# Last stage of a graph network with expert layer: where h plus beta is added to the normalised rows

### What is the reference?

```python
def _layernorm(x, axis=-1, eps=1e-05): ...

    def _L0_ffn_ref(x, gate_w, gate_b, w1, b1, w2, b2, gamma, beta):
        ...
        moe = jnp.sum(topk_w[..., None] * sel, axis=2)
        y = x + moe
        mu = jnp.mean(y, axis=-1, keepdims=True)
        var = jnp.var(y, axis=-1, keepdims=True)
        return (y - mu) / jnp.sqrt(var + EPS) * gamma + beta
    ...
    x = x + _L0_ffn_ref(_layernorm(x, axis=-1)[None], ...)[0]
    return x
```

### What does the change do?

TensorE multiplies the identity with a tile of `h` into a PSUM bank and adds beta to it by a product of a row of ones with beta's row. VectorE, which added beta in place, now adds that bank to the row and writes the result buffer; the wait for the buffer's earlier store moves to VectorE too. GpSimd's addition and its three extra rounds are gone.

```diff
-        in_b, own, offset_ready, acc_set, summed, var_ready, rstd_ready, moments, normed, scaled, res_ready = (
-            ...
+        in_b, own, offset_ready, acc_set, summed, var_ready, rstd_ready, moments, normed, base_ps, ones_set, res_ready = (
+            ...
+        ones_row = sb("ones_row_out", [1, P], F32)
+        base = lambda t: mem.bank[t % 8][:, 0:D]
...
-                for t in range(-3, TILES + 3):
+                for t in range(-3, TILES):
                     if 0 <= t + 3 < TILES:
                         gather(t + 3)
-                    if 0 <= t < TILES:
+                    if t >= 0:
                         pool.wait_ge(var_ready, t + 1)
                         power(nc, mem, mv[:, t % 4, 1:2], 1).then_inc(rstd_ready, 1)
-                    u = t - 3
-                    if 0 <= u < TILES:
-                        pool.wait_ge(scaled, u + 1)
-                        if u >= 4:
-                            pool.wait_ge(stored[u % 4], 16 * (u // 4))
-                        nc.gpsimd.tensor_tensor(res[:, u % 4, :], norm[:, u % 4, :], h[:, u, :], ALU.add).then_inc(res_ready, 1)
+
+            @block.tensor
+            def _(pe):
+                pe.wait_ge(ones_set, 1)
+                pe.wait_ge(in_b, 32)
+                for t in range(TILES):
+                    if t >= 8:
+                        pe.wait_ge(res_ready, t - 7)
+                    nc.tensor.matmul(base(t), mem.ident, h[:, t, :], start=True, stop=False)
+                    nc.tensor.matmul(base(t), ones_row[:], beta[0:1, :], start=False, stop=True).then_inc(base_ps, 1)
...
+                nc.vector.memset(ones_row[:], 1.0).then_inc(ones_set, 1)
                 dve.wait_ge(in_b, 32)
...
                     if v >= 0:
                         chain.wait(times)
-                        nc.vector.tensor_tensor(b, b, beta[:], ALU.add).then_inc(scaled, 1)
+                        dve.wait_ge(base_ps, v + 1)
+                        if v >= 4:
+                            dve.wait_ge(stored[v % 4], 16 * (v // 4))
+                        nc.vector.tensor_tensor(res[:, v % 4, :], b, base(v), ALU.add).then_inc(res_ready, 1)
```

More of the change, by code:

```diff
@@ L1768, in combine_stage @@
         st, mv, shift, offset = sb("acc_stats", [P, 2, 6], F32), sb("acc_mv", [P, 4, 2], F32), sb("acc_shift", [P, 4], F32), sb("minus_mean_rstd", [P, TILES], F32)
-        in_b, own, offset_ready, acc_set, summed, var_ready, rstd_ready, moments, normed, scaled, res_ready = (
-            sem(n) for n in ("ffn_rows_in", "combine_own", "offset_ready", "acc_set", "rows_summed", "acc_var", "acc_rstd", "moments_ready", "rows_normed", "rows_scaled", "res_ready"))
+        in_b, own, offset_ready, acc_set, summed, var_ready, rstd_ready, moments, normed, base_ps, ones_set, res_ready = (
+            sem(n) for n in ("ffn_rows_in", "combine_own", "offset_ready", "acc_set", "rows_summed", "acc_var", "acc_rstd", "moments_ready", "rows_normed", "h_beta_ps", "ones_set", "res_ready"))
+        ones_row = sb("ones_row_out", [1, P], F32)
+        base = lambda t: mem.bank[t % 8][:, 0:D]
         gathered = [sem(f"gathered{j}") for j in range(DEEP)]
```

### What does the profiler show before the change?

One profiled execution on the slowest core, in us unless ns is written; L12 is line 12 of the kernel. 1 busy time (PEld: TensorE's weight loads), 2 busy tenths in 40 slices (PEclk: granted clock), 3 DMA queues, 4 the chain that ended last, 5 costly groups with the idle time before them and its releaser, 6 DMA issues. The chain is left out here.

```text
span 4322.6 us, 68019 instructions
## 1 busy us (share of the span) xinstructions
PE 3421.3 (79%) x15026; PEld 2532.4 (59%) x15028; DVE 2623.8 (61%) x7061; ACT 1077.9 (25%) x2364; POOL 433.5 (10%) x444
## 2 busy tenths in 40 slices
PE   0879517777666689999989999999999982999900
PEld 0555304444333278888878888878888861666600
DVE  7997889999987687777741111134444453444466
ACT  0431102478999800000000000000000000222222
POOL 1530010000000000000000000001111111000077
PEclk6987559999999899999999999999999986999955
DMA  2000001245555477777667777767777746222232
GB/s 89 1 1 30 30 17 64 102 184 222 239 241 241 195 235 240 243 239 241 222 233 247 246 242 246 248 232 257 259 259 259 253 152 215 64 64 64 63 95 91
DMA packets 213482, 741.94 MB, mean 172 GB/s; under 512 B 26438, under 2 KB 102881, under 8 KB 207075
## 3 DMA queue, kind: packets, MB, share of 16 engines
q1 hardware_dynamic: 165432, 547.79, 38.5%
q10 hardware_dynamic: 36396, 163.77, 9.3%
q0 software_dynamic: 11520, 28.90, 2.0%
HBM read 539.62 MB, written 200.74 MB: 171 GB/s over the span
## 5 line engine op out<-in xcount | busy, mean ns | idle before, releaser
L1102 PE MATMUL psum<-counts_slot,h_hi 128*128 128x512 f32 x3528 | 1139.3, 404 | 33.4 <-DMA counts_slot<-counts 33.4
L1102 PE MATMUL psum<-counts_slot,h_lo 128*128 128x512 f32 x3528 | 1094.2, 391 | 0.0
L932 PE MATMUL psum<-hot_col,hot_lane 128*128 128x512 bf16 x2208 | 582.9, 401 | 251.1 <-DVE hot_col L907 154.8
L1102 PEld LDWEIGHTS psum<-counts_slot,h_lo 128*128 128x128 f32 x3528 | 665.0, 189 | 143.3
L1102 PEld LDWEIGHTS psum<-counts_slot,h_hi 128*128 128x128 f32 x3528 | 648.9, 189 | 157.4 <-issue 35.9
L907 DVE TENSOR_SCALAR hot_col<-iota_h,step_cols 128x512 bf16<-128x512 f16 x2208 | 632.3, 453 | 0.0
L932 PEld LDWEIGHTS psum<-hot_col,hot_lane 128*128 128x128 bf16 x2208 | 308.6, 145 | 525.6 <-issue 454.3
L1351 DVE TENSOR_TENSOR bn_rows<-bn_rows,counts_slot 128x512 f32<-128x512 f32 (+1 forms) x624 | 412.6, 661 | 49.6 <-DVE bn_rows L1351 34.5
L1366 DVE TENSOR_TENSOR z<-psum,bn_rows 128x256 f32<-128x256 f32 x147 | 62.4, 425 | 621.2 <-PE psum L1131 620.0
L957 ACT COPY bucket_tiles<-psum 128x512 f32<-128x512 f32 (+1 forms) x637 | 360.7, 566 | 194.0 <-POOLq L943 173.9
L960 ACT COPY psum<-zeros 128x512 f32<-128x512 f32 x636 | 382.6, 602 | 0.1
(11 more groups left out here) (292 smaller groups left out, 3717.9 us busy)
## 6 DMA issues: line engine op xcount, KB each, us to landing
counts_slot<-counts SPq DMA_DIRECT2D x540, 768.0 KB, 4.2
counts<-bucket_tiles ACTq DMA_DIRECT2D x180, 768.0 KB, 3.3
counts_slot<-counts SPq DMA_DIRECT2D x36, 1024.0 KB, 4.9
w<-in_L_ffn_w SPq DMA_DIRECT2D x32, 512.0 KB, 10.1
slot_x<-slot_rows SPq DMA_DIRECT2D x113, 128.0 KB, 2.0
slot_out<-slot_y SPq DMA_DIRECT2D x113, 128.0 KB
counts<-bucket_tiles ACTq DMA_DIRECT2D x12, 1024.0 KB, 3.9
counts_slot<-counts_last SPq DMA_DIRECT2D x45, 192.0 KB, 2.4
```

Source lines behind the costliest of these rows:

```text
L932: nc.tensor.matmul(mem.psum[:, bass.ds(bank, CHUNK)], hot_lane[:, j, :, i], hot_col[:, j, i, :], start=False, stop=False, skip_group_check ...
L1102: last = nc.tensor.matmul(sums_of[parity(n)][a][:, :], form(rows[:, s, a * P:(a + 1) * P]), form(mem.slot[b % SLOTS][:, i * CHUNK:(i + 1) ...
```

### How long did it take before?

| what | us |
|---|---|
| median of 3 runs (4321.04 to 4324.9) | 4323.37 |
| the profiled execution: time | 4324.38 |
| the profiled execution: span | 4322.6 |
| VectorE busy, whole span | 2623.8 |
| GpSimd busy, whole span | 433.5 |
| the first gather of the last stage begins | 4120.33 |

### Faster or slower?

Run time went down by 0.58%.

| | kernel before | changed kernel |
|---|---|---|
| median, us | 4322.2 (4 runs, 4320.92 to 4324.9) | 4297.88 (4 runs, 4294.62 to 4299.72) |
| the profiled execution: time, us | 4324.38 | 4298.34 |
| its span, us | 4322.6 | 4295.4 |

The ratio is 0.9942, with a 95% interval of 0.9925 to 0.9959: 24.3 us between the medians.

What follows compares the result with a forecast made beforehand. GpSimd was taken to set the pace of the last stage. Savings of 22.5 us (gathering tiles), 1.5 us (last three tiles) and about 2 us (end) make 26 us: 4323.4 - 26 = 4297.4 us, range 4291 to 4304.

Steps and rivals of the forecast that it cites:

- The gain per tile: Last stage, gathering tiles: powers 3.25 us apart instead of 3.78, saving 0.53 us on some 43 tiles, 22.5 us.
- The last three tiles: Last stage, tiles without gathers: VectorE's shorter shift saves about 0.5 us each, 1.5 us.
- At the end: End of the last stage: the last addition, 0.72 us, goes and operations waiting for its predecessors come earlier, about 2 us.
- VectorE's two new waits: Last stage, before VectorE's add: two more waits, which at a 3.25 us period fall into VectorE's idle time.
- The feared VectorE loop of 4.0 us a tile: Bank and store waits lengthen VectorE's loop past 3.78 us: 46 tiles lose 0.22 us each, about 4333 us; slower 0.02.
- The sum: Last stage: gathering tiles, last three tiles and end together save 26 us, from 4323.4 to 4297.4 us.
- a possible drag on the gathers: Last stage: if gathers run slower beside VectorE's read of PSUM, less than 26 us is saved.
- up to 32 us: Last stage: saving if gathers run freer than in the first tiles, instead of 26 us.

### Why the time fell as predicted

The main cause of the 24.3 us: the addition of h left GpSimd, whose own order sets the pace of this stage. For each tile that order was two gathers (issues of an indirect DMA), the power (which raises the variance to -1/2) and the addition. Powers came 3.78 us apart before and 3.25 us after, which alone gave 21.9 of the 25.6 us by which the stage shortened in the traces. An addition whose result nobody reads, put on GpSimd ahead of the power, where among the gathers it held up nothing else, put the powers 3.80 us apart and undid the whole change (ratio to the kernel before 1.0001, 0.9992 to 1.0011).

Point by point:

- The gain per tile was forecast from the first tiles of the old trace, which run before any addition is due: 0.53 us for some 43 tiles, written as 22.5 us (the product is 22.8). It measured 21.9 us, over 42 tiles with 0.52 us each.
- The last three tiles, where VectorE's loop binds, were to gain 1.5 us by a shift (VectorE's one-column instruction that takes the power's result) that is no longer held. They gained 1.6 us: the shift takes 0.16 us and not 0.68. That GpSimd's addition holds it was read only from their joint ends; an addition put back on GpSimd behind the power brought the hold back (0.56 us beside one of 0.61 us). The shift has two SBUF inputs, and the addition reads SBUF. This agrees with the Trainium skill, page "SBUF — State Buffer", section "Who interferes with whom": a VectorE instruction with two SBUF inputs contends with a GpSimd instruction that reads SBUF.
- At the end the last addition was to go and its predecessors to come earlier, about 2 us. From the last power to the last result 2.1 us were saved, but not by these terms alone, so the closeness is partly luck. The last addition and the step to it were 0.8 us and the shorter shift 0.5 us; the other 0.8 us came from VectorE's last two additions, 0.83 us each beside GpSimd's additions and 0.42 us without them, which the prediction did not have.
- VectorE's two new waits, for TensorE's bank and for the buffer's earlier store, were to be hidden, and were: its add waits 0.1 us in all over 49 tiles, and VectorE is idle 0.88 us a tile ahead of the shift. The feared VectorE loop of 4.0 us a tile did not come.
- The sum was 26 us; the stage in the trace gave 25.6. The medians differ by 24.3, and the profiled executions by 26.0 us. Single runs of the changed kernel lie up to 5 us apart, so the last microsecond or two are not evidence.

What the prediction took as a measured number without a reason: an addition of 0.727 us gave back only 0.53 us. The runs supply it. About 0.05 us was overlap with the neighbours. The other 0.15 us went into the first gather of a tile, 1.06 us before and 1.21 after: with the addition gone, the gather is issued 0.06 us after VectorE begins to multiply by gamma. In the kernel before, the held shift and the addition put the gather 0.21 us behind the start of that multiplication; in its first tiles, without additions, it was 0.06 us:

```profile
4137.11 0.42 DVE L1851 TENSOR_TENSOR acc_norm<-acc_norm,ffn_gamma 128x256 f32<-128x256 f32 x1
4137.17 1.21 POOL L1792 DMA_INDIRECT gathered<-slot_out,slots  x1 [0.17 <-issue]
...
4204.46 0.68 DVE L1848 SCALAR_TENSOR_TENSOR acc_shift<-acc_mv 128x1 f32<-128x1 f32 x1 [0.89 <-POOL acc_mv L860]
4205.06 0.41 DVE L1851 TENSOR_TENSOR acc_norm<-acc_norm,ffn_gamma 128x256 f32<-128x256 f32 x1
4205.27 1.06 POOL L1792 DMA_INDIRECT gathered<-slot_out,slots  x1 [0.16 <-issue]
```

With that multiplication left out of the changed kernel, the gather took 0.98 us and the powers were 3.03 us apart. VectorE's read of PSUM, which the prediction named as a possible drag on the gathers, ran beside that gather of 0.98 us and did not lengthen it. The prediction also allowed for up to 32 us if the gathers ran freer than in those first tiles. They did not, since the multiplication stands beside them in both.

What TensorE does in the change matters little. With TensorE left out and beta and h added one after the other by VectorE, the ratio to the kernel before was 0.9941 (0.9925 to 0.9958) against 0.9942 for the change; the stage was 4.0 us longer in the trace, 1.6 us of it among the gathers and 2.3 us in the last three tiles and behind them, as VectorE has more to do there. The timed runs do not tell the two apart.

### What carries over to other kernels?

Where one engine works without a break, look in the trace for a stretch in which the suspect operation is not yet due: its period is a measured forecast, side effects and all, and better than subtracting the operation's own length. When work leaves a binding engine, look first whether a neighbour's idle time holds it; here VectorE could take the whole addition, and a third engine was worth at most 4.0 of the 25.6 us. Taking away an operation that held up another engine also moves that engine's work in time, and what then collides can take back part of the gain: here 0.15 us a tile.

### What did the runs show of the hardware?

- A GpSimd addition of a 128x256 tile (f32) to itself took 0.61 to 0.62 us, of two different tiles 0.727 us. The runs do not show why.
- An indirect gather of 128 rows, issued by GpSimd, took 0.98 us with no VectorE multiplication beside it and 1.21 us when VectorE began a multiplication of two SBUF operands 0.06 us ahead of it. Beside a `scalar_tensor_tensor` of 128x256 that also reads two SBUF operands and began as early, it stayed at 0.98 us, and why that one does not lengthen it is open. An add of one SBUF and one PSUM operand, running beside the same gather, did not lengthen it either. This agrees with the Trainium skill, page "SBUF — State Buffer", section "Who interferes with whom", by which a VectorE instruction with at most one SBUF input, outside the 2-port modes, does not contend with GpSimd.
- Laying h plus beta of one tile took TensorE four matmuls of 0.71 us mean, a tile every 2.3 us while it ran ahead at the stage's start. That is under the 3.25 us of the stage, but not far under.
